# Router product with its operands swapped, the first pick moved ahead, and part of the one-hots made on GpSimd

### Which function is being tuned?

```python
x = x + xattn(layernorm(x), ctx_512, ...)
x = x + attn(layernorm(x), ...)
x = x + ffn(layernorm(x), ...)

# ffn, x of 2048 tokens x 512
var = mean(square(x), axis=-1)
router_input = x * rsqrt(var + 1e-06) * rsqrt(F) * router_scale
logits = einsum('gsd,de->gse', router_input, router_logits)      # 8 experts
probs = softmax(logits)
_, choices = approx_max_k(logits, k=2)
weights = probs / sum(indicator(choices) * probs)
# every token goes to its two experts, sorted by expert:
gate_out = ragged_dot(x[xs_indices], w_gate, group_sizes=tokens_per_expert)
activation = gelu(gate_out[:, 0]) * gate_out[:, 1]
expert_outputs = ragged_dot(activation, linear, group_sizes=tokens_per_expert) * per_expert_scale
out = einsum('blkd,blk->bld', expert_outputs[back], combine_weights)
```

### What does the change do?

The router product now holds a tile of tokens still and streams the 8 columns of the router's weights, so its result is tokens by experts at once; the 8x512 result, its copy and the turn back are gone. It waits tile by tile for the copied tokens. VectorE copies the unscaled logits in `pick` and scales them in `below_top`. `pick(0)` and `locate(0)` come before the normalisation of the last four tiles. In each group GpSimd makes the row and slot one-hots of the second choice for tiles 2 and 3, after `locate` of that group; the inversion waits for both engines.

```diff
@@ gpsimd
+            for g in range(NG):
+                pool.wait_ge(located, g + 1)
+                at_least(pool, inverted, g - 1)
+                for t in range(SOME - SHARED, SOME):
+                    at = g * SOME + t
+                    pool.tensor_scalar(row_hot(g, 1)[:, t, :], iota_p, row[:, 1, at:at + 1], None, ALU.is_equal).then_inc(hot_pool, 1)
+                    pool.tensor_scalar(slot_hot(g, 1)[:, t, :], iota_c, col[:, 1, at:at + 1], token[:, at:at + 1],
+                                       ALU.is_equal, ALU.mult).then_inc(hot_pool, 1)
@@ tensor, router
-                pe.wait_ge(turned_out, SOME * (g + 1))
-                at_least(pe, logit_t_out, g - 1)
-                for c in range(KC):
-                    mm = pe.matmul(logits_t[g % 2][0:E, :], rw[:, c, :], xnt[g % 2][:, c, :], start=(c == 0), stop=(c == KC - 1))
-                mm.then_inc(logit_t_full, 1)
-
-            def turn_logits(g):
-                pe.wait_ge(logit_t_out, g + 1)
                 at_least(pe, chosen_done, g - 1)
                 for t in range(SOME):
-                    tr = pe.transpose(logits[g % 2][:, t * E:(t + 1) * E], logit_t[g % 2][0:E, t * P:(t + 1) * P], ident[0:E, 0:E])
-                tr.then_inc(logit_full, 1)
+                    pe.wait_ge(turned_out, SOME * g + t + 1)
+                    for c in range(KC):
+                        mm = pe.matmul(logits[g % 2][:, t * E:(t + 1) * E], xnt[g % 2][:, c, t * P:(t + 1) * P], rw[:, c, :],
+                                       start=(c == 0), stop=(c == KC - 1))
+                mm.then_inc(logit_full, 1)
@@ tensor, invert
-                pe.wait_ge(hot_done, TOPK * (1 + SOME) * (g + 1))
+                pe.wait_ge(hot_done, (TOPK * (1 + SOME) - SHARED) * (g + 1))
+                pe.wait_ge(hot_pool, 2 * SHARED * (g + 1))
@@ scalar
-            def logits_out(g):
-                act.wait_ge(logit_t_full, g + 1)
-                at_least(act, logit_full, g - 1)
-                act.activation(logit_t[g % 2][0:E, :], logits_t[g % 2][0:E, :], ACT.Copy).then_inc(logit_t_out, 1)
@@ vector, pick
-                dve.tensor_tensor(logit[:, some, :], raw, inv_rms[:, some, None].broadcast_to([P, SOME, E]), ALU.mult)
+                dve.tensor_copy(logit[:, some, :], raw)
@@ vector, one_hot
-                    made = dve.tensor_tensor(row_hot(g, j), row[:, j, group(g), None].broadcast_to([P, SOME, P]),
-                                             iota_p[:, None, :].broadcast_to([P, SOME, P]), ALU.is_equal)
+                    mine = SOME if j == 0 else SOME - SHARED
+                    made = dve.tensor_tensor(row_hot(g, j)[:, 0:mine, :], row[:, j, g * SOME:g * SOME + mine, None].broadcast_to([P, mine, P]),
+                                             iota_p[:, None, :].broadcast_to([P, mine, P]), ALU.is_equal)
@@ vector, locate
-                    return (g - 1, n) if g > 0 else None
+                    return (g - 1, n) if g > 0 and n < TOPK * HOT - SHARED else None
...
+                dve.sem_inc(located, 1)
@@ vector, below_top
+                dve.wait_ge(rms_done, 1)
+                dve.tensor_tensor(logit[:, some, :], logit[:, some, :], inv_rms[:, some, None].broadcast_to([P, n, E]), ALU.mult)
@@ vector, order
             dve.tensor_scalar(var[:, FIRST:NT], mv[:, FIRST:NT, 1], LN_EPS, None, ALU.add).then_inc(var_done, 1)
+            pick(0)
             dve.wait_ge(rstd_done, 1)
...
             dve.tensor_scalar(mean_sq[:, :], mean_sq[:, :], RMS_EPS, None, ALU.add).then_inc(rms_in, 1)
+            locate(0)
             for t in range(FIRST, NT):
                 dve.tensor_scalar(normed_tile(t), x_sb[:, t, :], mv[:, t, 0:1], rstd[:, t:t + 1],
                                   ALU.subtract, ALU.mult).then_inc(normed, 1)
-            dve.wait_ge(con_in, 16)
-            dve.wait_ge(zeroed, 3)
-            dve.wait_ge(rms_done, 1)
-            pick(0)
-            locate(0)
             gate_up_low(0, 0, range(CH_GU // 2))
...
-            for n in range(6, TOPK * HOT):
+            for n in range(6, TOPK * HOT - SHARED):
                 one_hot(NG - 1, n)
```

More of the change, by code:

```diff
@@ L1106, in mixture_of_experts @@
         hots = ew[:, 1, NP2:NP2 + KC].rearrange("p n k d -> p (n k) d")
-        logit_t = (poly, inner)
         turn = psum("turn", [P, 2, KC, P])
@@ L1112, in mixture_of_experts @@
         logits = (logits_even, down)
-        logits_t = (gate, up)
         ranks = psum("ranks", [P, 2, SOME, E])
@@ L1118, in mixture_of_experts @@
         rw_done, turned, turned_out = sem("rw_done"), sem("turned"), sem("turned_out")
-        logit_t_full, logit_t_out, logit_full = sem("logit_t_full"), sem("logit_t_out"), sem("logit_full")
+        logit_full = sem("logit_full")
         stat, var_done, rstd_done, xn_out = sem("stat"), sem("var_done"), sem("rstd_done"), sem("xn_out")
@@ L1122, in mixture_of_experts @@
         route, chosen_done, ranked, ranks_read = sem("route"), sem("chosen_done"), sem("ranked"), sem("ranks_read")
-        hot_done, inverted = sem("hot_done"), sem("inverted")
+        hot_done, hot_pool, located, inverted = sem("hot_done"), sem("hot_pool"), sem("located"), sem("inverted")
+        SHARED = SOME // 2
         slot_done, table_done = sem("slot_done"), sem("table_done")
@@ L1224, in _ @@
             load_gate_up(1, 0, range(CH_GU // 2))
-            sp.wait_ge(logit_t_full, NG - 1)
+            sp.wait_ge(logit_full, NG - 1)
             load_down(0)
@@ L1345, in _ @@
             router(0)
-            turn_logits(0)
             turn_tokens(1)
@@ L1349, in _ @@
             router(1)
-            turn_logits(1)
             turn_tokens(2)
@@ L1353, in _ @@
             router(2)
-            turn_logits(2)
             turn_tokens(3)
@@ L1358, in _ @@
             router(3)
-            turn_logits(3)
             invert(1)
@@ L1435, in tokens_out @@
                     if t % SOME == 0:
-                        at_least(act, logit_t_full, g - 1)
+                        at_least(act, logit_full, g - 1)
                     at = t % SOME * P
                     act.activation(xnt[g % 2][:, :, at:at + P], turn[:, t % 2, :, :], ACT.Copy).then_inc(turned_out, 1)
-            def logits_out(g):
-                act.wait_ge(logit_t_full, g + 1)
-                at_least(act, logit_full, g - 1)
-                act.activation(logit_t[g % 2][0:E, :], logits_t[g % 2][0:E, :], ACT.Copy).then_inc(logit_t_out, 1)
             def exponent(some, n):
@@ L1464, in _ @@
             tokens_out(0)
-            logits_out(0)
             tokens_out(1)
             round_gate_up(0, 0, range(CH_GU // 2))
-            logits_out(1)
             tokens_out(2)
             round_gate_up(0, 0, range(CH_GU // 2, CH_GU))
-            logits_out(2)
             exponent(EARLY, 1)
             tokens_out(3)
-            logits_out(3)
             exponent(LATE, 2)
@@ L1560, in pick @@
                 dve.wait_ge(logit_full, g + 1)
-                dve.tensor_tensor(logit[:, some, :], raw, inv_rms[:, some, None].broadcast_to([P, SOME, E]), ALU.mult)
+                if g == 0:
+                    dve.wait_ge(con_in, 16)
+                    dve.wait_ge(zeroed, 3)
+                dve.tensor_copy(logit[:, some, :], raw)
                 for t in range(SOME):
```

### What does the profiler show before the change?

One profiled execution on the slowest core, in us unless ns is written; L12 is line 12 of the kernel. 1 busy time (PEld: TensorE's weight loads), 2 busy tenths in 40 slices (PEclk: granted clock), 3 DMA queues, 4 the chain that ended last, 5 costly groups with the idle time before them and its releaser, 6 DMA issues. The chain is left out here.

```text
span 1115.7 us, 24687 instructions
## 1 busy us (share of the span) xinstructions
PE 1037.7 (93%) x9672; PEld 843.5 (76%) x9673; DVE 639.3 (57%) x1163; ACT 311.1 (28%) x522; POOL 138.1 (12%) x172
## 2 busy tenths in 40 slices
PE   5879999899999999999999998866999999999993
PEld 4768888788887888878888887535878778778882
DVE  4677887664553556444555564786464666465551
ACT  4233344121121112121211111223343445255331
POOL 0000000000000000000000000201333333333431
PEclk9889999999999999999999998986999999999998
DMA  7000030001100110001100110744453664563432
GB/s 258 11 6 8 5 100 2 3 1 58 38 2 2 57 39 1 2 3 56 39 1 1 39 38 2 253 157 137 97 163 60 167 168 89 134 165 57 95 57 38
DMA packets 45122, 72.72 MB, mean 65 GB/s; under 512 B 6400, under 2 KB 14720, under 8 KB 45056
## 3 DMA queue, kind: packets, MB, share of 16 engines
q1 hardware_dynamic: 28544, 43.53, 11.6%
q0 software_dynamic: 7920, 18.76, 8.8%
q10 hardware_dynamic: 8592, 9.44, 2.7%
HBM read 53.56 MB, written 18.16 MB: 64 GB/s over the span
## 5 line engine op out<-in xcount | busy, mean ns | idle before, releaser
L739 PE MATMUL proj<-xt_hi,sa_wq_hi 128*128 128x512 f32 x256 | 101.7, 397 | 0.0
L740 PE MATMUL proj<-xt_lo,sa_wq_hi 128*128 128x512 f32 x256 | 99.8, 390 | 0.1
L741 PE MATMUL proj<-xt_hi,sa_wq_lo 128*128 128x512 f32 x256 | 99.7, 389 | 0.0
L739 PE MATMUL proj<-sa_wo_hi,sa_ot_hi 128*128 128x512 f32 x240 | 97.6, 407 | 0.0
L740 PE MATMUL proj<-sa_wo_lo,sa_ot_hi 128*128 128x512 f32 x240 | 94.3, 393 | 0.0
L741 PE MATMUL proj<-sa_wo_hi,sa_ot_lo 128*128 128x512 f32 x240 | 94.3, 393 | 0.0
L917 DVE TENSOR_TENSOR sa_qt<-proj,consts 128x512 f32<-128x512 f32 x64 | 44.1, 689 | 84.4 <-PE proj L741 84.4
L925 DVE TENSOR_TENSOR x<-proj,x 128x512 f32<-128x512 f32 x64 | 43.6, 682 | 67.5 <-PE proj L741 67.5
L1732 DVE TENSOR_TENSOR moe_at_lo<-moe_turn,moe_at_hi 128x512 fp32r<-128x512 f32 x35 | 24.1, 688 | 83.8 <-ACT moe_at_hi L1487 83.8
L735 POOL TENSOR_TENSOR rstd<-var,rsqrt_power 128x4 f32<-128x4 f32 x3 | 3.4, 1117 | 473.9 <-DVE var L966 473.9
L1381 PE MATMUL moe_gate<-moe_ew,moe_xgt_hi 128*128 128x512 f32 x140 | 57.0, 407 | 3.9 <-DVE moe_half_gelu L1713 2.2
(11 more groups left out here) (247 smaller groups left out, 2371.3 us busy)
## 6 DMA issues: line engine op xcount, KB each, us to landing
moe_gu_raw<-experts_dram SPq DMA_DIRECT2D x32, 512.0 KB, 4.1
moe_dn_raw<-experts_dram SPq DMA_DIRECT2D x16, 512.0 KB, 6.1
out_dram<-x SPq DMA_DIRECT2D x4, 1024.0 KB, 4.3
x<-x_dram SPq DMA_DIRECT2D x1, 3584.0 KB, 14.6
raw<-aq_dram ACTq DMA_DIRECT2D x3, 1024.0 KB, 5.1
raw<-ao_dram ACTq DMA_DIRECT2D x3, 1024.0 KB, 5.2
xn_dram<-x SPq DMA_DIRECT2D x3, 1024.0 KB, 12.5
raw<-xq_dram ACTq DMA_DIRECT2D x4, 256.0 KB, 6.0
```

The lines of the kernel that those rows point to most:

```text
L739: pe.matmul(out, lhs_hi, rhs_hi, start=first, stop=False)
L740: pe.matmul(out, lhs_hi, rhs_lo, start=False, stop=False)
L741: return pe.matmul(out, lhs_lo, rhs_hi, start=False, stop=last)
```

### What were the times without the change?

| What | Value |
|---|---|
| Time, median of 3 | 1116.95 us (1116.1 to 1116.99) |
| Profiled execution: its own time, its span | 1117.42 us, 1115.7 us |
| Busy over the span: PE, DVE, ACT, POOL | 1037.7, 639.3, 311.1, 138.1 us |
| Window 707.5 to 716: PE, DVE busy; granted clock | 5.87, 5.47 us; 1.00 |
| Window 716 to 724 | 6.86, 5.69 us; 1.00 |
| Window 724 to 732 | 6.68, 6.96 us; 1.00 |
| Window 732 to 740 | 6.98, 7.15 us; 1.00 |
| Window 740 to 752 | 4.21, 11.18 us; 0.64 |
| Window 752 to 762 | 2.97, 6.71 us; 0.50 |
| Window 762 to 784 | 19.59, 14.19 us; 0.80 |
| Last `slots` product begins, slot table's last step ends | 751.89, 754.65 us |
| GpSimd: memset 128x520; copy 128x1; power 128x16 | 0.53; 0.18; 3.13 us |
| VectorE: last four normalised tiles, together | 1.91 us |

### What was expected?

VectorE was taken to set the routing stage's end, with TensorE level only at the picks. Terms 1.2 + 1.2 + 2.65 - 0.4 = 4.6 us, less 0.6 us for the clock, gave 1113.0 us, range 1110.5 to 1115.5 us.

### What happened to the run time?

About level: a run takes 0.47% more time than it did.

| | Before | After |
|---|---|---|
| Median of six runs each, same chip | 1116.53 us (1114.37 to 1116.99) | 1121.42 us (1119.55 to 1124.07) |
| Ratio, 95% interval | | 1.0047 (1.0031 to 1.0063) |
| Profiled execution: own time, span | 1117.42 us, 1115.7 us | 1119.65 us, 1117.9 us |
| Granted clock over that span | 0.972 | 0.963 |
| Routing stage, first turn to first copy of a slot column | 708.33 to 754.71: 46.38 us | 706.85 to 755.74: 48.89 us |

The change made the kernel slower by 4.9 us between the medians; 1113.0 us had been forecast. The profiled execution is the second fastest of the six, so it shows the lower part of the loss: 2.5 us in the routing stage and 1.2 us behind it, less 1.5 us by which the attention blocks happened to end earlier.

What follows compares the result with a forecast made beforehand.

Steps and rivals of the forecast that it cites:

- the sixteen small products of a group: Router product on TensorE: 16 products of about 0.20 us each, 3.2 us after the change against 3.61 us before.
- a halved clock: TensorE's longer pauses inside the routing stage might halve its clock: last two router products 3 us more each; 0.6 us deducted.
- the end of the whole stage: Routing stage, 708 to 754 us: VectorE sets its end, and TensorE ties with it only at the picks.
- The gain that was expected: Routing stage: 1.2 + 1.2 + 2.65 - 0.4 = 4.6 us, before 0.6 us was taken off for the clock.
- The second pick: Its beginning on VectorE: about 1.2 us of the gain from earlier first logits is kept by then.
- the first logits: Start of the routing stage: expected near 713.7 us in place of 716.3 us, without the 1.58 us inverse-norm wait.
- VectorE's waits for ranks and logits: Between later steps of the routing stage: these waits, about 1.2 us together, were to go.
- Each locate with one-hots between its steps: In three groups slot one-hots filled a gap between dependent steps, so moving work saves VectorE 0.6 us three times.
- The last group: One-hots taken from VectorE in the last group of the routing stage were to save 0.85 us.
- the four operations of a group: GpSimd's one-hots: 2 us after the last locate, hidden because VectorE still needs 3.5 us.
- The tail to slower that was named: GpSimd's one-hots cost 2 us or more each, last inversion waits 4.5 us; halved clock gives 1118 us; slower 0.08.

### Why was the prediction wrong?

**The main cause of the loss.** The swapped router product made TensorE lose its full clock in the middle of the routing stage. The granted clock was 1.00 (2.4 GHz) from 708 to 740 us before; after, it was 0.50 (1.2 GHz) from 716 to 724 us and 0.71 on average up to 740 us, although the rows show TensorE busy all the time. It fell behind the first product that streams 8 columns for each held tile of 128x128, with no pause of TensorE over 0.34 us between the stage's first turn and the fall. The second product took 6.97 us in place of 3.60 us, and VectorE waited for it, 1.81 us ahead of the second locate in place of 0.39 us. With the swap as the only change the kernel was slower too, 1126.19 us against 1118.72 us, ratio 1.0071. With the columns padded from 8 to 64 as the only difference to the changed kernel, the clock was 1.00 up to 724 us and the second product took 3.77 us. The changed kernel with only the old router put back came to 1.0012. The changed kernel with 64 columns in place of 8 and with one pause filled by products that nobody reads kept the clock at 1.00 up to 732 us and at 0.94 to 740 us, and its stage took 44.88 us in place of 48.89 us. So about 4.0 us is what the lost clock costs there, and with the clock kept the stage is 1.5 us shorter than the 46.38 us of before. That is the stage alone: the whole kernel came to 1115.41 us against 1116.80 us, ratio 0.9998 (0.9987 to 1.0009), which is no gain clear of the noise.

The page "TensorE: Matmul & The Clock Gate" of the Trainium skill, section "What's actually happening", says that the throttled state is the default one and that activity releases it. The trace agrees in part: filling a pause with products brought the next router product from 7.07 to 3.76 us. But busy time in the rows was not enough to keep the clock: the changed kernel showed 8.00 us busy of 8 us at 0.50, and there the measurement decides.

**The step that failed.** The prediction priced the sixteen small products of a group at 0.20 us each, from two rank products of 32 columns that ran at full clock beside long-streaming work, and took 3.2 us for every group. The first group took 3.64 us and the others 3.87 to 6.97 us. It did name a halved clock, but tied it to longer pauses, late in the stage, and took off 0.6 us for it. The clock fell already before the second product, with no longer pause ahead, and cost about 4.0 us. The cause it missed is that the new product is itself what the clock fell behind.

**The path was misread too.** The prediction had VectorE set the end of the whole stage, with TensorE level with it only at the picks. Before the change the chain that ended last ran through TensorE and ScalarE from 708.33 to 735.8 us and only then through VectorE, which had waited for TensorE three times since the second pick, for 0.23 to 0.46 us each. So there was next to no room for a slower product: the second locate began 21.0 us after the stage's first turn in the changed kernel, 18.7 us before the change, and 18.4 us in the changed kernel with the clock kept, where the chain passes to VectorE at 716.2 us, after the first group.

**Pauses matter as well, in the second place.** With the columns of the changed kernel padded to 64 the second product was back at 3.77 us, but TensorE was then early and paused for 3.01 us, and the third took 7.07 us. With this pause filled as well, the third took 3.76 us. With the swap alone and 64 columns a pause of 2.21 us was followed by a second product of 7.07 us, ratio 1.0041; there no kernel filled the pause. So the forecast that pauses would endanger the clock was right in kind, only this was not the first thing to strike.

**The gain that was expected was too high even at full clock: 1.5 us, not 4.6 us.** The kernel that kept the clock shows the terms, all counted from the first turn of the stage. The second pick began 0.4 us earlier than before, not 1.2 us: the first logits came after 6.1 us and not after 5.4 us, in the main because the product took 3.7 us and not 3.2 us. From there to the end of the last locate 1.4 us was saved, not 2.6 us. VectorE's waits for ranks and logits fell from 1.47 us to 0.88 us, 0.63 us of it ahead of the last locate, where 1.2 us had been taken off. Each locate with one-hots between its steps took 4.10 us in place of 4.60 us (0.6 us expected), and the third and the fourth pick, beside GpSimd, took 1.95 us in place of 1.80 us. The last group lost 0.3 us where 0.85 us had been counted as gain, because its inversion waited for GpSimd. 0.4 + 1.4 - 0.3 is the 1.5 us of the stage.

**GpSimd's one-hots did not stay hidden.** Two microseconds for the four operations of a group had been assumed; in the last group of the changed kernel they took 4.15 us (748.65 to 752.80 us), ended 0.8 us after VectorE's own work, and released the last inversion. The tail to slower that was named, one-hots of 2 us each, hit one of them (2.53 us), but in the first group, where nobody waited. They are not the main loss: 0.8 us is small beside 4.0 us, and with all one-hots back on VectorE the kernel took 1125.68 us against 1118.72 us, ratio 1.0067. The page "SBUF — State Buffer" of the Trainium skill, section "SBUF: two separate sides", says that a VectorE instruction with two inputs in SBUF and a GpSimd instruction that reads SBUF exclude each other from a shared pair of ports, by a lock that is held for the whole instruction. The trace agrees in kind: the same row one-hot took 0.60 us in a middle group and 2.53 us beside VectorE's two subtractions of weights, which have two inputs in SBUF. The lock itself no row shows.

**The moved first pick** came 2.4 us earlier from the first turn in the changed kernel, but it lives on the early logits: with the old router product put back and the rest of the change kept, VectorE idled for 4.82 us in front of it and the stage was 1.6 us longer than before.

**What stays open.** The medians differ by 4.9 us and the profiled executions by 2.2 us. Of the unprofiled runs only span and mean clock are known: the six of the changed kernel go from 1119.55 us at 0.964 to 1124.07 us at 0.957, so the slower ones had less clock, but where in the kernel they lost it no row shows. One candidate is the fourth product, which took 5.19 us in this profile and 6.97 us in both other kernels with 8 columns (the swap alone, and the change with all one-hots on VectorE). Why the third product ran near full clock again (3.87 us) after the second had taken 6.97 us, and what it is in a product of 8 columns that the chip answers to, stays open as well. Nor was the gain of GpSimd's part measured at a steady clock.

### What carries over to other kernels?

When operands are swapped so that a product streams a few columns for each loaded tile, price what follows it at half the clock as well, and look at the granted clock per stretch rather than at busy time. In a stage where two engines take turns, an engine made faster also pauses longer, and the pause can take back what was won. The cure tried here was wider operands and filler products: the columns cost 0.04 us in the first group, and the fillers ran in a pause. Before pricing a change on one engine, read from the chain that ended last which engine sets the time, group by group. Work given to GpSimd beside a busy VectorE should be priced well above what it takes beside small work (the four operations of a group took 2.8 us in the second group, 5.4 us in the first and 4.15 us in the last), and end well ahead of what waits for it.

### What was not expected of the hardware?

- The clock fell with TensorE's rows almost without a gap (0.34 us). Eight turns of 128x128 took 1.07 us, the next eight, 1.4 us later, 1.90 us, behind a product of 8 columns.
- 64 streamed columns for each held tile cost about as much as 8 at full clock: 3.68 us against 3.64 us for the sixteen products of the first group.
- Behind a wait of 2.21 us the next product, of 64 columns, ran at half clock all through (7.07 us), while a wait of 1.47 us shortly before an old 512-column product did not touch it (3.60 us). The length of the wait alone does not settle it: behind waits of 1.55 and 1.56 us ahead of the last rank products, in two kernels with 64 columns, the first rank product took 0.41 us in the one and 0.64 us in the other.
- The sixteen products of a group took 6.97 us at half clock and 3.64 us at full clock, nearly twice as long: no part of them hides the clock.
